# Moving the operands of rounded matmuls in SBUF: three pads and a stride of 128

## The edit

Three unnamed buffers are put in as pads, of 32, 24 and 56 floats for each partition, ahead of w_qkv_hi, conv_hi and x_lo. above_scan, which holds a place free, grows by the 24 floats. The two buffers of the MLP's last w1 columns get 128 columns for each k in place of 106, and the product takes the first 106 of them.

```diff
         st12 = ExitStack()
+        sb("to_w_qkv_hi", [P, 32], stack=st12)
         w_qkv_hi = sb("w_qkv_hi", [P, 3, KD, D], F32R, stack=st12)
...
+        sb("to_conv_hi", [P, 24], stack=st1)
         conv_hi = sb("conv_hi", [P, KR, T], F32R, stack=st1)
...
-        above_scan = sb("above_scan", [P, 352], stack=st2)
+        above_scan = sb("above_scan", [P, 376], stack=st2)
...
         x_hi = sb("x_hi", [P, KD * (T + 1)], F32R)
+        sb("to_x_lo", [P, 56])
         x_lo = sb("x_lo", [P, KD * (T + 1)], F32R)
...
-        w1_last_hi = sb("w1_last_hi", [P, KD, G_LAST + HLAST], F32R)
-        w1_last_lo = sb("w1_last_lo", [P, KD, G_LAST + HLAST], F32R)
+        w1_last_hi = sb("w1_last_hi", [P, KD, P], F32R)
+        w1_last_lo = sb("w1_last_lo", [P, KD, P], F32R)
...
                     product(bank[4][0:G_LAST + HLAST, :], [
-                        (w[:, k, :], h[:, k, :]) for k in range(KD)
+                        (w[:, k, 0:G_LAST + HLAST], h[:, k, :]) for k in range(KD)
```

## What the kernel has to compute

```python
x = x + gated_scan(layernorm(x))        # x @ W_in.T (256 -> 768), causal conv, @ W_g.T (384 -> 768), scan, @ W_out.T
x = x + aft_local(layernorm(x), ctx)    # q, k, v = emb @ wq, wk, wv; exp weights of pos_bias; MLP 256 -> 1024 -> 256
for l in range(2):                      # starts from layernorm(x)
    h = shift_token(x)
    q, k, v = split(h @ wqkv[l])        # 256 -> 3 * 512, 8 heads of 64
    x = x + local_attention(q, k, v) @ wo[l]
    h = layernorm(shift_token(x))
    a, g = split(h @ w1[l] + b1[l])     # 256 -> 2 * 682
    x = x + (a * gelu(g)) @ w2[l] + b2[l]
```

## The kernel as it stood

| | before |
|---|---|
| median of 3 runs | 982.89 us (982.35 to 983.26) |
| profiled execution, its own time | 981.32 us |
| its span | 979.5 us |
| PE busy | 919.2 us (94%), 5688 matmuls |
| DVE busy | 675.9 us (69%) |
| ACT busy | 513.8 us (52%) |
| POOL busy | 425.4 us (43%) |

### One profiled run, no edit

One profiled execution on the slowest core, in us unless ns is written; L12 is line 12 of the kernel. 1 busy time (PEld: TensorE's weight loads), 2 busy tenths in 40 slices (PEclk: granted clock), 3 DMA queues, 4 the chain that ended last, 5 costly groups with the idle time before them and its releaser, 6 DMA issues.

```text
span 979.5 us, 17517 instructions
## 1 busy us (share of the span) xinstructions
PE 919.2 (94%) x5688; PEld 770.3 (79%) x5688; DVE 675.9 (69%) x1706; ACT 513.8 (52%) x1221; POOL 425.4 (43%) x420
## 2 busy tenths in 40 slices
PE   5999987999999969999999899999999999889998
PEld 4778876787878848888888778887888888768887
DVE  6889787476767687776767456667777667746563
ACT  5577740404040437667676734465766666654442
POOL 4432633022220387767676300007776767631110
PEclk9999998999999989999999899999999999999999
DMA  7201022000000000000001020000000000000001
GB/s 258 76 1 65 22 76 82 1 1 0 0 1 1 23 0 1 5 20 0 22 0 36 15 101 14 4 27 1 2 24 0 22 0 20 20 15 17 30 25 47
DMA packets 15717, 26.34 MB, mean 27 GB/s; under 512 B 1643, under 2 KB 12257, under 8 KB 14897
## 3 DMA queue, kind: packets, MB, share of 16 engines
q1 hardware_dynamic: 15664, 25.69, 8.0%
HBM read 20.53 MB, written 2.10 MB: 23 GB/s over the span
## 4 chain that ended last, share of the span: by engine, by line
PE 73%; DVE 12%; ACT 6%; POOL 3%; issue 3%; SPq 1%; DMA 1%; ACTq 0%; DVEq 0%; POOLq 0%
PE bank L1607 34%; PE bank L1956 6%; PE bank L1910 5%; PE bank L1816 5%; PE bank L1934 5%; PE bank L1920 4%; ACT probs L1474 3%; PE bank L1897 2%; PE bank L1779 2%; PE bank L1762 1%; PE bank L1944 1%; DVE y L836 1%; DVE normed L1137 1%; PE bank L2029 1%; PE bank L2026 1%
## 5 line engine op out<-in xcount | busy, mean ns | idle before, releaser
L1474 ACT ACTIVATE probs<-bank,row_min 128x256 f32<-128x256 f32 (+1 forms) x256 | 110.6, 459 | 119.4 <-DVE row_min L1062 119.4
L583 POOL TENSOR_TENSOR norms<-norms,minus_half 128x16 f32<-128x16 f32 x32 | 93.6, 2924 | 2.7
L1062 DVE CUSTOM_DVE_ANT_0 bank<-bank,mask 128x256 f32<-128x256 f32 (+1 forms) x256 | 90.7, 426 | 5.7 <-PE bank L1910 5.6
L1607 PE MATMUL bank<-wqkv_hi,x_hi 128*128 128x512 f32 x192 | 81.6, 425 | 1.9 <-DVE rot L1038 1.1
L1607 PE MATMUL bank<-wqkv_lo,x_hi 128*128 128x512 f32 x192 | 76.0, 396 | 0.0
L1607 PE MATMUL bank<-wqkv_hi,x_lo 128*128 128x512 f32 x192 | 75.4, 393 | 0.0
L1199 DVE SCALAR_TENSOR_TENSOR hidden<-bank,lcols,hidden 128x512 f32<-128x512 f32 (+1 forms) x48 | 35.9, 749 | 51.9 <-PE bank L1607 27.5
L565 POOL TENSOR_TENSOR q_tok<-rot 128x512 f32<-128x512 f32 x32 | 41.2, 1288 | 58.1 <-DVE rot L1038 58.1
L1920 PE MATMUL bank<-ident,probs 128*128 128x128 f32 x448 | 62.6, 282 | 3.9 <-ACT probs L1474 3.9
L1083 DVE TENSOR_TENSOR inner<-inner,bank 128x256 f32 (+1 forms) x32 | 13.5, 421 | 73.1 <-PE bank L1956 73.1
L1607 PE MATMUL bank<-t_hi,wm_hi 128*128 128x512 f32 x160 | 63.6, 397 | 0.0
(11 more groups left out here) (255 smaller groups left out, 2632.3 us busy)
## 6 DMA issues: line engine op xcount, KB each, us to landing
w_stage<-in_wm_l_dram SPq DMA_DIRECT2D x8, 534.0 KB, 3.5
w_stage<-in_wqkv_dram SPq DMA_DIRECT2D x2, 1536.0 KB, 7.5
out_dram<-stream SPq DMA_DIRECT2D x8, 256.0 KB, 2.4
emb<-in_ctx_dram SPq DMA_DIRECT2D x1, 1536.0 KB, 6.5
inner<-in_w_gate_dram SPq DMA_DIRECT2D x1, 1152.0 KB, 10.5
stream<-in_x_dram SPq DMA_DIRECT2D x2, 512.0 KB, 5.9
stream<-in_x_dram SPq DMA_DIRECT2D x1, 1024.0 KB, 13.0
ew<-in_pos_bias_dram SPq DMA_DIRECT2D x1, 1024.0 KB, 11.7
```

Of the source, the lines that this page charges most:

```text
L583: pool.tensor_tensor(norms[:, 2, :], norms[:, 1, :], minus_half[:, :], ALU.pow).then_inc(c_rn, 1)
L1062: dve.tensor_tensor_reduce(logits, logits, mask[:, 2 * P - nk:2 * P], 1.0, FAR, ALU.add, ALU.min, row_min[:, w % 2, 2 * i + e:2 * i + e + ...
L1474: act.activation(probs[:, i, e, 0:nk], logits, ACT.Exp, bias=row_min[:, w % 2, h:h + 1], scale=-1.0, accum_out=row_sum[:, w % 2, h:h + 1]) ...
L1607: ins = pe.matmul(out, stationary, moving, start=(first and i == 0), stop=(last and i == len(terms) - 1))
```

## Measured

Change in run time: -0.41%.

The changed kernel takes 979.56 us, median of 13 executions (977.24 to 982.32), against 983.11 us for the kernel before in the same series (981.29 to 984.26): 3.55 us less. The ratio is 0.9959, with a 95% interval of 0.9950 to 0.9968: faster by 0.32 to 0.50%. The profiled execution took 977.50 us, with a span of 975.8 us (981.32 and 979.5 before).

A forecast was written before the change was run, and what follows sets the result against it. TensorE was taken to bound the kernel, busy 919.2 of 979.5 us. Gains of 2.5 us (w_in, gates, cross-attention w_qkv) and 1.0 us (layers' qkv), with 0 for the MLP, sum to 3.5 us: 979.4 us, range 975.5 to 983.3.

The forecast's parts named there:

- The first two parts: w_in, w_gate and cross-attention w_qkv: 504 products by 7 ns, 3.5 us, of which 70% on the path: 2.5 us less.
- The layers' qkv: Layers' qkv, 576 products: full relief 4.0 us, a quarter counted as two of three already agree in residue: 1.0 us less.
- The MLP: Layers' MLP: the 480 wm products keep unmatched columns, so no gain was counted.
- the last columns: MLP's last columns, taken as 96 products: their two buffers end on a residue of their own, gain 0.
- The forecast's slower way: 480 MLP products at a worse residue, 7 ns each, 3.4 us, no relief elsewhere: 986.3 us; slower by over 0.2%: 0.07.
- the rival with no change: The a_hi products are quick through other engines' work beside them; time stays 982.9 us; within 0.2%: 0.31.

## Looking back

### Why the prediction was right, and where its sum was not

The forecast was 979.4 us, 3.5 us less, because operands that begin at one residue by 256 bytes let a rounded product go by in 227 ns rather than 234. Its starts were added up from sizes rounded up to 32 bytes, as the author's estimate; the a products' agreement does not need the rounding, and for the gates the runs bear it out (below the table of rates). The measured 979.56 us is 3.55 us less. The mechanism holds for the products that were to be matched. That the sum agrees to 0.05 us is luck: its two terms were too large, the MLP's small gain and the clock's large one were missing from it, and the errors cancelled.

**Main cause.** Of the 3.55 us, about 1.95 us come from products that follow each other faster and about 1.6 us from fewer falls of TensorE's clock. The next product's weights are loaded beside a running product: in the kernel before a gate product of 0.39 us and the load for the next one, 0.19 us, both start at 37.15 us. Where the moving operand and those weights begin at different residues by 256 bytes, the next product starts 4 to 8 ns later than the 227 ns of the a products (the first matmuls of the cross part's MLP), which began alike all along. That the next product's weights count, and not its own, is seen in the layers: of the three products of a triple, only the one after which x_lo is loaded got quicker with x_lo matched (235 to 228 ns); the one that has x_lo as its own weights stayed at 231. The change took the gates from 234 to 227 ns and w_in from 232 to 227. That it is the difference of residues was shown both ways: with conv_hi and w_gate matched at another residue the gates kept 227 ns, and with a_hi put 32 bytes off, the a products, whose residues agree before and after the change, went from 227 to 234 ns and the cross part grew by 1.06 us. Pads of 256 bytes at the same places changed no rate, and the time stayed (ratio 0.9997, 0.9988 to 1.0006). At equal granted clock, 0.990, 13 executions of the kernel before took 981.73 us on average and 8 of the changed one 979.78: 1.95 us, near the 1.85 us that the full-clock stretches of the traces add up to.

**The first two parts: 2.5 us forecast, 0.91 us measured.** This step failed in its size. The forecast gave w_in, the gates and the cross part's w_qkv 7 ns each, and put 70% of that on the path. The 216 gates gained 7 ns, but the 144 w_in and 144 w_qkv products 5 ns. Of them 432 lie in stretches at full clock (the other 72, of w_qkv, lie where the clock fell and are not counted), where they could give 2.6 us; 0.91 us, about a third, arrived. The gate stretch kept 1.11 us. The stretch around the first w_in products lost 0.12 us though its products were quicker: matmuls waited there for VectorE's t_lo, 3.5 us in the first part before and 3.7 after. In the cross part 72 w_qkv products gained 5 ns each, 0.36 us, and nothing arrived: 157.95 us before and after. In each batch TensorE next turns a_tok for the a products, and for that it waits for ScalarE's ek. The first two lines are of the kernel before, the last two of the changed one; idle time and what ended it stand in brackets:

```profile
223.88 1.23 PE L1792 MATMUL bank<-ident,a_tok 128*128 128x128 f32 x8 [1.24 <-ACT ek L1372]
...
274.12 1.14 PE L1792 MATMUL bank<-ident,a_tok 128*128 128x128 f32 x8 [1.32 <-ACT ek L1372]
```

```profile
221.99 1.24 PE L1795 MATMUL bank<-ident,a_tok 128*128 128x128 f32 x8 [1.37 <-ACT ek L1375]
...
272.22 1.15 PE L1795 MATMUL bank<-ident,a_tok 128*128 128x128 f32 x8 [1.46 <-ACT ek L1375]
```

These two waits grew by 0.27 us, and those for VectorE's a_lo behind them by 0.06 us: a quicker product only waits longer. The other side: when the a products were made slower by 5.7 ns on average with a pad of 8 floats, about 1.1 us in all, the cross part kept 1.06 us of it: the trace shows no idle time between them.

**The layers' qkv: 1.0 us forecast, 0.44 us measured over both attentions at full clock (0.74 us in a second profile of the changed kernel).** The forecast counted a quarter of a full relief, since all three kinds were slow with only x_lo unmatched. The product that streams while x_lo is loaded went from 235 to 228 ns. Of the two that begin at one residue with x_hi before and after, one stayed at 231 ns and one rose from 233 to 236 ns, which gives back part of the gain. So matched starts are not enough for 227 ns here. In the few triples beside which ScalarE alone was at work (6 to 13 products of each kind) all three fell to 227 ns, from 701 to 681 ns a triple; where VectorE and GpSimd were at work too (57 to 91 of each kind), the triple fell only from 699 to 695 ns. The small gain goes with their activity; that they cause it was not tried.

**The MLP: nothing forecast, 0.50 us measured.** The forecast held that the wm products stay unmatched, and they do, but they moved to other differences, and the triple fell from 699 to 695 ns. A mismatch is not one price: by their medians, unmatched products in these traces stood between 229 and 235 ns. For the last columns nothing was forecast either, rightly: the two buffers begin at a residue 32 floats off t_hi, and with the pad of x_lo alone the two MLPs took 0.25 us less than with the stride of 128 and the other pads as well; which of these costs it was not tried. (They are 48 products, not the 96 that the forecast had.)

**The clock: not in the forecast, about 1.6 us of the median.** 3.55 us less 1.95 us at equal clock leaves 1.6 us for fewer falls of the granted clock to half speed. This is a subtraction, and rough, since one fall costs more or less by the work that it hits; the two profiles differ by 1.77 us in the stretches with falls. That the clock gained was not luck: a second series of the changed kernel had mean clocks of 0.990 to 0.993 in all five executions and a median of 977.67 us. With x_lo's pad, 13 of 26 executions were above 0.990; without it, over the kernel before, the one with the first two pads and the one with pads of 256 bytes, none of 75. The first two pads alone did not bring it, nor did pads of 256 bytes. In the profiles every kernel without that pad has a pair of falls in a layer (543 and 557 us before, 855 and 869 us with the first pads alone), and none of the four profiles with it has one between 378 us and its last few us. A pair costs about 2.05 us. So the residue of x_lo and of the buffers behind it brings it; by what step a few ns a product keep the clock up was not found, and stays open.

The forecast's slower way, 986.3 us because the MLP's products come to stand at worse differences, did not come: they were 4 ns a triple quicker. Nor did the rival with no change hold, by which the a products were quick because of what other engines did beside them: with the same company but a_hi 32 bytes off, they took 234 ns.

### What to carry to other kernels

Where TensorE is the bound and large products stand back to back, print the addresses of both operands and make them agree by 256 bytes. A pad took no time of its own here (ratio 0.9997 with pads of 256 bytes), and the distance between starts in the trace tells at once whether it took (227 or 234 ns for 512 columns). Beside busy VectorE and GpSimd, expect less: matched products of the layers' qkv stayed at 231 to 236 ns. Count the gain only where no other engine's result is waited for before the next group: here 0.91 of a possible 2.6 us (216 products by 7 ns, 216 by 5) arrived in the first parts. With differences of 0.2%, compare executions at equal mean clock, or the same stretch between the same two instructions in two traces, and ask apart whether a change moves the clock itself.

### What the hardware did that was not expected

- The rate of matmuls depends on the difference of two start addresses modulo 256 bytes: in the first two parts 227 ns at 0, 232 to 235 ns at 32 bytes (w_in and a with residues matched elsewhere), 231 to 232 ns at 128 bytes, 234 to 235 ns at the gates' 40 and 0 floats. Pads of 256 bytes changed no rate (gates 234 to 235 ns, w_in 232 with them). Smaller differences than 32 bytes were not tried.
- A difference of 0 does not always give 227 ns. In the kernel before, twelve a products from 229.72 to 232.44 us went at 227 ns while VectorE was busy with L854 and L859, but the 24 beside its reductions of ek and ekv (L815) took 231 ns on average, and in the layers matched products took 231 to 236 ns. What sets this was not tried.
- The mean granted clock moved with the layers' residues: never above 0.990 in 75 executions without x_lo's pad, above it in 13 of 26 with it. At the same kernel, 0.988 in place of 0.990 cost 1.5 us (983.09 against 981.63).
- The mean granted clock of one and the same kernel spreads from execution to execution: 0.984 to 0.990 in 25 executions of the kernel before. What sets it was not found.
